# Layer 1's weights all load behind layer 0's inputs, and two queues share the first chunks' stores and loads

### What is the reference?

```python
e = jnp.stack([tbl_0[ids[:, 0]], ..., tbl_38[ids[:, 38]]], axis=1)   # 512 x 39 x 32
hidden = x = e
for i in range(3):                                                   # W0 1521x200, W1 and W2 3900x200
    z = jnp.einsum('bmd,bnd->bmnd', x, hidden).reshape(B, -1, D)
    cur = jax.nn.relu(jnp.einsum('bcd,co->bod', z, Ws[i]) + bs[i][None, :, None])
    if i != 2:
        hidden, direct = cur[:, :100, :], cur[:, 100:, :]
    else:
        direct = cur
    finals.append(direct)
z = jnp.sum(jnp.concatenate(finals, axis=1), axis=-1)                # 512 x 400
h = jnp.concatenate([z, dense_ctx], axis=1)
h = jnp.maximum(h @ W_top1 + b_top1, 0.0)
h = jnp.maximum(h @ W_top2 + b_top2, 0.0)
y = h @ W_top3
```

### What was edited?

Before, ScalarE's queue loads piece 0 of layer 1's weights at the start and piece 1 behind chunk 0's pairs, and they are split behind units 1 and 2. After, SyncE's queue loads piece 0 behind the last pairs and piece 1 behind the first `hidden`, and the pieces are split behind units 9 and 10, with pieces 2 to 4 behind 11 to 13 as before. Chunk 0's `x_own` and second part are loaded by SyncE's queue and its first part by ScalarE's. ScalarE's queue stores chunk 1 ahead of the first unit, chunk 2 behind unit 0's `z_hi` and chunk 3 behind unit 1's; SyncE's stores chunks 4 to 7, each ahead of the loads of the chunk before it.

```diff
--- before.py
+++ after.py
@@ -139,14 +139,13 @@
 assert PASSES[0] == (0, 0) and PASS_OF[1, 0] not in HALVED and PASS_OF[2, 0] not in HALVED
 
 
-EARLY_PIECES = 2
+STORED_BY_ACT = {0: 2, 1: 3}
 
 
 LO_FIRST = (END_UNIT[0] - 1,)
 
 
-SPLIT_BEHIND = {FIRST_UNIT[PASS_OF[1, 0]] - 1 + n: FIRST_PIECE[1] + n for n in range(EARLY_PIECES, LAYER_PIECES)}
-SPLIT_BEHIND |= {1 + n: FIRST_PIECE[1] + n for n in range(EARLY_PIECES)}
+SPLIT_BEHIND = {FIRST_UNIT[PASS_OF[1, 0]] - 1 + n: FIRST_PIECE[1] + n for n in range(LAYER_PIECES)}
 W2_PASSES = [PASS_OF[1, CHUNKS - LAYER_PIECES + n] for n in range(LAYER_PIECES)]
 SPLIT_BEHIND |= {FIRST_UNIT[p] + 2: FIRST_PIECE[2] + n for n, p in enumerate(W2_PASSES)}
 
@@ -281,16 +280,22 @@
             engine.dma_start(mirror[0:PAIR_ROWS, first:first + count], w0_mirror[:, first:first + count]
                              ).then_inc(mirror_loaded[n], 16)
 
-        def load_pairs(engine, c):
-            slot, p = c % PAIR_SLOTS, PASS_OF[0, c]
+        def wait_rows(engine, c):
             if c >= PAIR_SLOTS:
 
                 engine.wait_ge(products_made, END_UNIT[PASS_OF[0, c - PAIR_SLOTS]])
             engine.wait_ge(x_stored[c], 16 * (2 if c else GATHERS))
+
+        def load_own(engine, c):
+            slot = c % PAIR_SLOTS
             engine.dma_start(x_own[slot][0:PAIR_ROWS],
                          x_rows[c, 0:FIELDS, :].unsqueeze(1).to_broadcast([FIELDS, TURNS, CHUNK])
                          ).then_inc(pairs_loaded[slot][0], 16)
-            for part, (start, count) in enumerate(units_of(p)):
+
+        def load_partners(engine, c, parts):
+            slot, p = c % PAIR_SLOTS, PASS_OF[0, c]
+            for part in parts:
+                start, count = units_of(p)[part]
 
                 first = x_rows[c, start:start + count, :]
                 partners = bass.AP(tensor=first.tensor, offset=first.offset,
@@ -298,6 +303,21 @@
                 engine.dma_start(pairs[slot][0:PAIR_ROWS, start:start + count].rearrange("p i s -> p (i s)"), partners
                              ).then_inc(pairs_loaded[slot][part], 16)
 
+        def load_pairs(engine, c):
+            wait_rows(engine, c)
+            load_own(engine, c)
+            load_partners(engine, c, range(len(units_of(PASS_OF[0, c]))))
+
+        def store_rows(engine, c, first, count, row):
+            rows = x_rows[c, row:row + count * GATHER_FIELDS, :].rearrange("f (b d) -> (f b) d", d=DIM)
+            engine.dma_start(rows.rearrange("(q r) d -> r q d", r=GATHER),
+                             gathered[0:GATHER, c, first:first + count]).then_inc(x_stored[c], 16)
+
+        def store_x(engine, c):
+            engine.wait_ge(gathered_chunk[c], 16 * GATHERS)
+            store_rows(engine, c, 0, GATHERS, 0)
+            store_rows(engine, c, 0, REPEATED_GATHERS, FIELDS)
+
         def turned(p):
             return mix[p % BANK_SLOTS][0:HIDDEN, :, 0:CHUNK]
 
@@ -311,30 +331,18 @@
 
         @block.sync
         def _(sp):
-            def store_x(c):
-
-
-                def store(first, count, row):
-                    rows = x_rows[c, row:row + count * GATHER_FIELDS, :].rearrange("f (b d) -> (f b) d", d=DIM)
-                    sp.dma_start(rows.rearrange("(q r) d -> r q d", r=GATHER),
-                                 gathered[0:GATHER, c, first:first + count]).then_inc(x_stored[c], 16)
-
-                if c > 0:
-                    sp.wait_ge(gathered_chunk[c], 16 * GATHERS)
-                    store(0, GATHERS, 0)
-                    store(0, REPEATED_GATHERS, FIELDS)
-                    return
+            def store_first():
                 for q in range(GATHERS):
                     sp.wait_ge(gathered_first[q], 16)
                     if q < REPEATED_GATHERS:
 
-                        first = x_rows[c, q * GATHER_FIELDS, :]
+                        first = x_rows[0, q * GATHER_FIELDS, :]
                         rows = bass.AP(tensor=first.tensor, offset=first.offset,
                                        ap=[[DIM, GATHER], [FIELDS * CHUNK, 2], [1, DIM]])
-                        sp.dma_start(rows, gathered[0:GATHER, c, q:q + 1].to_broadcast([GATHER, 2, DIM])
-                                     ).then_inc(x_stored[c], 16)
+                        sp.dma_start(rows, gathered[0:GATHER, 0, q:q + 1].to_broadcast([GATHER, 2, DIM])
+                                     ).then_inc(x_stored[0], 16)
                     else:
-                        store(q, 1, q * GATHER_FIELDS)
+                        store_rows(sp, 0, q, 1, q * GATHER_FIELDS)
 
             def load_hidden(g, grid, part):
                 p, slot = GRID_PASSES[g], g % GRID_SLOTS
@@ -376,17 +384,19 @@
 
             sp.dma_start(all_ids[0:GATHER], ids).then_inc(ids_loaded, 16)
             load_mirror(sp, W0_PIECES - 1)
-            store_x(0)
-            store_x(1)
-            load_pairs(sp, 1)
-            store_x(2)
-            for c in range(2, CHUNKS):
-                if c + 1 < CHUNKS:
-                    store_x(c + 1)
+            store_first()
+            wait_rows(sp, 0)
+            load_own(sp, 0)
+            load_partners(sp, 0, [1])
+            for c in range(1, CHUNKS):
+                if max(STORED_BY_ACT.values()) < c + 1 < CHUNKS:
+                    store_x(sp, c + 1)
                 load_pairs(sp, c)
+            load_raw(sp, FIRST_PIECE[1])
             load_fields(0, 0, 0, UNIT, 0)
             wait_stored(0)
             load_hidden(0, 0, 0)
+            load_raw(sp, FIRST_PIECE[1] + 1)
             load_fields(0, 0, UNIT, FIELD_TILES[0] - UNIT, 1)
             load_raw(sp, FIRST_PIECE[1] + 2)
             load_raw(sp, FIRST_PIECE[1] + 3)
@@ -513,14 +523,15 @@
                     load_mirror(act, n)
             for tile, source in [(ident[:], identity), (bias[0:HIDDEN], biases), (top1_bias[:], b_top1)]:
                 act.dma_start(tile, source).then_inc(small_loaded, 16)
-            load_raw(act, FIRST_PIECE[1])
             for n in range(W0_PIECES):
                 split_hi(n)
-            load_pairs(act, 0)
-            for n in range(1, EARLY_PIECES):
-                load_raw(act, FIRST_PIECE[1] + n)
+            wait_rows(act, 0)
+            load_partners(act, 0, [0])
+            store_x(act, 1)
             for k in range(len(UNITS)):
                 make_hi(k)
+                if k in STORED_BY_ACT:
+                    store_x(act, STORED_BY_ACT[k])
                 p, n = UNITS[k][0], k - FIRST_UNIT[UNITS[k][0]]
                 if PASSES[p][0] == 1 and n in (1, 2):
                     sum_layer0(PASSES[p][1], n - 1)
@@ -630,7 +641,6 @@
             for k in range(len(UNITS)):
                 if k in LO_FIRST:
                     make_lo(k)
-                    split_lo(SPLIT_BEHIND[k])
                 if k + 1 < len(UNITS):
                     make_products(k + 1)
                 if k not in LO_FIRST:
```

### What did one profiled run look like?

One profiled execution on the slowest core, in us unless ns is written; L12 is line 12 of the kernel. 1 busy time (PEld: TensorE's weight loads), 2 busy tenths in 40 slices (PEclk: granted clock), 3 DMA queues, 4 the chain that ended last, 5 costly groups with the idle time before them and its releaser, 6 DMA issues.

```text
span 387.3 us, 6023 instructions; the slowest of 8 cores (381.8 to 387.3 us)
## 1 busy us (share of the span) xinstructions
PE 349.0 (90%) x2359; PEld 344.4 (89%) x2359; DVE 340.7 (88%) x228; ACT 232.3 (60%) x639; POOL 28.4 (7%) x29
## 2 busy tenths in 40 slices
PE   0046699898999999999999999999999999999997
PEld 0046689897999999999999999999999999999997
DVE  1265788899999999999999999999999999999952
ACT  1133455493758495858685747476666666766652
POOL 4888000000000000000000000000000000000000
PEclk9999699999999999999999999999999999999999
DMA  6485769997749685858575474899282828360000
GB/s 191 88 238 139 230 193 260 274 260 245 171 117 233 180 203 145 224 158 201 160 187 169 125 181 112 214 212 255 61 248 56 227 67 216 97 186 2 0 2 0
DMA packets 24022, 63.21 MB, mean 163 GB/s; under 512 B 7337, under 2 KB 12877, under 8 KB 23891
## 3 DMA queue, kind: packets, MB, share of 16 engines
q1 hardware_dynamic: 20001, 57.49, 55.5%
q10 hardware_dynamic: 3226, 5.03, 4.5%
q0 software_dynamic: 768, 0.32, 0.7%
HBM read 60.66 MB, written 2.17 MB: 162 GB/s over the span
## 4 chain that ended last, share of the span: by engine, by line
PE 75%; DMA 12%; DVE 6%; SPq 3%; issue 2%; POOL 2%; ACT 0%; ACTq 0%
PE mix L687 70%; DMA x_rows<-gathered 7%; DMA hidden<-hidden_rows 3%; DVE z_lo L617 3%; DVE z L611 2%; PE mix L727 2%; POOL gathered L431 2%; SPq L298 1%; SPq L290 1%; DVE w_split L578 1%; DMA all_ids<-ids 1%; SPq L319 1%; PE mix L706 1%; DMA gathered<-table,table_rows 1%; PE mix L740 0%
## 5 line engine op out<-in xcount | busy, mean ns | idle before, releaser
L687 PE MATMUL mix<-w_split,z_hi 126*128 126x400 f32 (+2 forms) x1094 | 220.4, 351 | 25.0 <-ACT z_hi L453 25.0
L687 PEld LDWEIGHTS mix<-w_split,z_hi 126*128 126x128 f32 (+2 forms) x1094 | 197.0, 191 | 25.0 <-issue 24.9
L453 ACT ACTIVATE z_hi<-z 126x1792 fp32r<-126x1792 f32 (+5 forms) x91 | 136.9, 1505 | 97.6 <-DVE z L611 97.6
L617 DVE TENSOR_TENSOR z_lo<-z,z_hi 126x1792 fp32r<-126x1792 f32 (+5 forms) x91 | 161.4, 1775 | 0.1
L611 DVE TENSOR_TENSOR z<-fields,hidden 126x1792 f32<-126x1792 f32 (+3 forms) x81 | 145.1, 1791 | 7.4 <-PE mix L687 5.2
L687 PEld LDWEIGHTS mix<-w_split,z_lo 126*128 126x128 f32 (+2 forms) x1094 | 135.8, 193 | 15.1 <-DVE z_lo L617 14.9
L687 PE MATMUL mix<-w_split,z_lo 126*128 126x200 f32 (+2 forms) x1094 | 137.7, 276 | 11.3 <-DVE z_lo L617 11.3
L504 ACT ACTIVATE mix<-mix,bias 100x32 f32<-100x32 f32 x176 | 45.5, 261 | 0.0
L504 ACT ACTIVATION_READ_ACCUMULATOR mix<-mix,bias 100x1 f32 x176 | 37.1, 211 | 0.0
L460 ACT ACTIVATE copied<-mix 128x400 f32<-128x400 f32 x23 | 11.6, 505 | 36.6 <-PE mix L687 24.5
L611 DVE TENSOR_TENSOR z<-pairs,x_own 117x1792 f32<-117x1792 f32 (+2 forms) x10 | 16.6, 1657 | 18.3 <-DMA pairs<-x_rows 18.3
(11 more groups left out here) (33 smaller groups left out, 33.4 us busy)
## 6 DMA issues: line engine op xcount, KB each, us to landing
fields<-x_rows SPq DMA_DIRECT2D x16, 882.0 KB
fields<-x_rows SPq DMA_DIRECT2D x16, 756.0 KB
fields<-x_rows SPq DMA_DIRECT2D x16, 640.0 KB, 12.1
pairs<-x_rows SPq DMA_DIRECT2D x6, 819.0 KB
hidden<-hidden_rows SPq DMA_DIRECT2D x16, 252.0 KB
w_raw<-w SPq DMA_DIRECT2D x3, 700.0 KB, 13.8
hidden<-hidden_rows SPq DMA_DIRECT2D x16, 128.0 KB, 10.2
w_raw<-w SPq DMA_DIRECT2D x3, 600.0 KB, 14.3
```

What stands on the lines that cost most here:

```text
L453: act.activation(z_hi[k % Z_SLOTS][area(k)], z[k % Z_SLOTS][area(k)], ACT.Copy).then_inc(hi_made, 1)
L617: dve.tensor_tensor(z_lo[k % Z_SLOTS][area(k)], z[k % Z_SLOTS][area(k)], z_hi[k % Z_SLOTS][area(k)].bitcast(F32), ALU.subtract).then_inc(l ...
L687: mm = pe.matmul(place[:, b, 0:len(halves) * MIX], part[k % Z_SLOTS][rows, i, P * b:P * (b + 1)], w[layer][rows, halves[0]:halves[-1] + 1, ...
```

### How fast was the old version?

| | |
|---|---|
| time, median of 3 runs | 389.91 us (389.76 to 391.11) |
| the profiled execution's own time | 389.12 us |
| its span, slowest core (the cores: 381.8 to 387.3) | 387.3 us |
| TensorE busy | 349.0 us, 90% |
| VectorE busy | 340.7 us, 88% |
| ScalarE busy | 232.3 us, 60% |
| GpSimd busy | 28.4 us, 7% |
| GB/s over the span | 163 |

### Faster or slower?

New time over old: 1.0066, so slower.

| | before | after |
|---|---|---|
| time, median of 6 runs each | 389.79 us (389.06 to 391.11) | 392.48 us (391.36 to 393.25) |
| ratio | 1 | 1.0066, 95% interval 1.0046 to 1.0087 |
| span of the profiled execution, slowest core | 387.3 us | 389.5 us |
| the cores' spans | 381.8 to 387.3 us | 384.8 to 389.5 us |

The account below looks back on a forecast made before the run. Bound by its inputs' DMAs up to about 70 us, then by VectorE until TensorE takes over at 96.24 us. Terms -4 + 3 + 3 = +2 us gave 391.9 us, range 388.0 to 395.0 us.

Parts of the forecast that it names:

- The splits on VectorE's path: Layer 1: two splits of 1.62 and 1.40 us, free before, now stand where VectorE never waits; 3.0 us more.
- The 700 KB ahead of the first hidden: Before layer 1: piece 0's bytes stand ahead of the first hidden load and at 232 GB/s cost 3.0 us.
- Layer 0's lead: Layer 0: chunk 2's store lands earlier on ScalarE's queue, and all later chunks come about 4 us earlier.
- all later chunks would keep their rhythm: Layer 0, behind chunk 2: later chunks keep their spacing and so each come about 4 us earlier, an estimate.
- Chunk 2 itself: Layer 0: its store, issued at about 23 us on ScalarE's queue, lands at about 26.5 us, before about 30.6.
- layer 1 does not start 1 us earlier: Start of layer 1: the prediction had it only about 1 us earlier, after the 700 KB's 3.0 us.
- The way to the other side: Layer 0 gives 6 us, 700 KB cost 1, splits 3: 388 us; chance of faster by over 0.5% 0.17.

### Why was the prediction right, and where a term of it was off?

The prediction said 391.9 us, slower by 2 us, as the sum of three terms: 4 us won in layer 0, 3 us lost to 700 KB of weights ahead of layer 1's first hidden load, 3 us lost to two splits on VectorE's path. Measured were 392.48 against 389.79 us, slower by 2.7 us (ratio 1.0066, 1.0046 to 1.0087). The two costs were rightly seen. That the total came so near is in part luck: the gain was forecast well too large, the 700 KB somewhat too dear, and one wait was left out.

**The main cause: late weights, for two reasons that add.** The kernel before, changed only so that the first two pieces of layer 1's weights load and split late, takes 393.30 us, ratio 1.0103. The changed kernel with those two pieces loaded and split early again, and only the sharing of the two queues kept, takes 389.15 us, ratio 0.9989 (0.9964 to 1.0015), which is the time before. So the weights lose the time. The queues, once the weights are late, seem to give some of it back: the ratio falls from 1.0103 to 1.0066, though the two intervals overlap (1.0070 to 1.0137 and 1.0046 to 1.0087).

**The splits on VectorE's path, forecast at 3.0 us: 2.85 us.** The prediction held that two splits of 1.62 and 1.40 us were free where they stood, ahead of a wait, and are paid where they stand now. From layer 1's first product to the last break in which TensorE waits before the final layers it is 26.15 or 26.16 us on every core before. With the two pieces loaded early and split late it is 28.99 or 29.00 on seven of eight cores, with both early again 26.15 or 26.16 on seven of eight. And when the two remainders were made on GpSimd, which held up VectorE by 5.37 us there on one core, the stretch was 31.53 us on it. That the splits were free where they stood is less sure: in the changed kernel with both pieces loaded early, splitting them early too shortened the mean of the cores' spans by 1.75 us (385.78 to 384.03, nine executions each), so about 1 us was paid in layer 0. In the kernel before this was not tested by itself. All else being equal the end moves by what VectorE loses in this stretch.

**The 700 KB ahead of the first hidden, forecast at 3.0 us: 2.6 to 3.0 us.** The weights' part alone, on the kernel before, raises VectorE's wait for the first hidden from 1.16 to 3.80 us (mean of the cores) with layer 0's last product in its old place. Taking the 700 KB from ahead of the hidden load in the changed kernel lowers it from 3.49 to 0.52. In the change as a whole the wait rose by 2.33 us. With the 700 KB behind the hidden load the time stays at 392.43 us, as the second product's fields then come late: the DMA engines are full in that stretch (share 1.02, 261 GB/s), and the order of the queue only says who waits. The Trainium skill, "DMA: Bandwidth & Descriptors", section "Queues, rings and completion order", says that each DMA engine consumes the descriptors of one issuing engine's queue in ring order; these two runs agree with it, by 2.64 and 2.97 us.

**Layer 0's lead, forecast at 4 us on all later chunks: 2.3 us, and less in two repeats.** This is the term that was mis-sized. On core 7, from which the prediction took its lines, chunk 7's product did come 4.0 us earlier (60.18 in place of 64.15 us). But core 7 was the slowest core before, and the mean over the cores moved from 61.53 to 59.21. Two more kernels have the same layer 0 as the changed one, that with piece 0 behind the hidden load and that with the remainders on GpSimd. Their means are 60.43 and 60.13, a lead of 1.1 and 1.4 us.

The step that failed is that all later chunks would keep their rhythm behind chunk 2. Chunk 2 itself did better than forecast: on core 7 its store was issued at 19.90 us, forecast at about 23, and its inputs were requested at 23.48 us in place of 30.60. Its product came 5.6 us earlier as the mean (32.59 in place of 38.22). But chunk 3's inputs were requested at 33.56 us on core 7, before at 33.44, and as the mean only 0.5 us earlier (32.41 in place of 32.92); its product came 2.4 us earlier (40.45 in place of 42.88). Ahead of that request SyncE's queue has chunk 4's store, which waits until GpSimd has gathered chunk 4's rows. It was issued at 32.22 us on core 7, before at 32.29. On seven of the eight cores chunk 3's request followed 0.84 to 0.95 us behind this store. On core 7 alone it was 1.34 us: chunk 3's own store, issued at 24.20 us right behind the end of its gather (24.18), took 9.01 us to land. And for the last chunk the chain of waits runs through GpSimd's gathers alone on six of the eight cores of the changed kernel (core 0: issued at 38.45 us, landed 5.84 us later, stored at 44.31), before on three. Core 7, from which the prediction was made, is bound by stores in both. Where the trace has every event, chunk 4's gather landed at 31.0 to 31.7 us in the changed kernel (three cores), 0.01 or 0.02 us ahead of its store's issue; before it landed at 28.5 to 30.2 us (four cores), 1.2 to 3.8 us ahead of it. So the gathers, whose instructions the change does not touch and for which the prediction had no term, cap the lead from chunk 3 on.

Whether the lead needs both parts of the change is not settled. With the weights late alone chunk 7 came at 61.47 us, with the queues shared alone at 61.83, with both at 59.21 to 60.43. But the first two are one execution each, and their mean spans over all executions leave room for a gain of about 1 us in each.

**So layer 1 does not start 1 us earlier.** Its first product is at 67.27 us as the mean of the cores, before at 67.13. On core 7 alone it was 1.5 us earlier.

**Not in the sum:** layer 1's second product now waits for its fields, by 0.38 us as the mean and 0.86 us on core 7, since 600 KB of piece 1 stand ahead of them. For core 7: 1.53 us won by the first product, 3.79 us lost behind it, together 2.26; its span grew by 2.2 us. For the mean core (the stretch behind the first product grew by 3.33 us, of which 2.85 are the splits and 0.38 this wait): 0.14 + 3.33 = 3.5 us, and the mean span grew from 384.3 to 387.8. The time follows the slowest core and moved 2.7 us.

**The way to the other side** was that layer 0 gives 6 us and the 700 KB cost 1. Neither came: layer 0 gave 1.1 to 2.3 us, and the 700 KB cost 2.3 to 3.0.

**Not the clock.** The changed kernel's granted clocks are lower (0.978 to 0.991 by core, before 0.991 to 0.994), but TensorE waits for VectorE once more at 98.50 us, behind the dips, and from such a last break to the end it is 291.0 to 291.1 us on every core of before and after. Core 6 of the changed kernel had a granted clock of 1.00 from 66 to 100 us, and its stretch from layer 1's first product to that break was the longest of the eight, 30.13 us. So the lower clock is not the reason for the time.

### What carries over to other kernels?

Before moving a small piece of work, ask of the engine that carries it whether it waits there: 3 us of VectorE's time cost about 1 us or nothing ahead of a wait and nearly all of their length behind the last one. Before carrying one chunk's gain over to those behind it, look for what else they wait for: here GpSimd's gathers came no sooner. Look for a stretch whose length is the same on all cores while its start varies; what comes ahead of it and what lies within it can then be priced apart. A forecast by the lines of one core, above all the slowest, should be held against the mean of the cores before it is carried over to all chunks.

### What did the runs show of the hardware beyond that?

**GpSimd holds up VectorE.** With the remainders of the two pieces made on GpSimd the changed kernel took 393.93 us. While GpSimd subtracted two tiles in SBUF for 3.19 and 3.79 us, VectorE's product and remainder of two SBUF tiles took 4.85 and 4.56 us in place of 2.02, so each ended about one normal duration after GpSimd's end (69.21 + 3.19 + 2.02 = 74.42, seen 74.29). The Trainium skill, "SBUF — State Buffer", section "Who interferes with whom", says that a VectorE operation with two inputs in SBUF and a GpSimd operation that reads SBUF exclude each other for a whole instruction, whichever starts first; by that rule, the trace agrees, and GpSimd was no place for this work. I had named the risk before the run and not counted it.

**A lower clock behind a break, and once it did cost.** In the changed kernel with the two pieces loaded and split early again, core 0's TensorE waited 1.98 us up to 74.06 and then ran without another break. Windows of that core, with busy us of PE, PEld, DVE, ACT and POOL, clock, DMA share and GB/s:

```profile
70.00:77.00 7.00, 5.02 (x26) 4.69 (x24) 6.96 (x5) 2.57 (x4) 0.00 (x0) 0.79 0.99 271
77.00:82.00 5.00, 5.00 (x22) 4.96 (x21) 4.32 (x4) 3.69 (x11) 0.00 (x0) 0.61 0.96 257
82.00:97.00 15.00, 15.00 (x105) 14.69 (x103) 15.00 (x11) 10.23 (x19) 0.00 (x0) 1.00 0.71 212
```

The granted clock was 0.79 and 0.61 of full speed, a mix of the two levels 1.2 and 2.4 GHz, and back at 1.00 from 82 us on. Here TensorE did not catch up before VectorE did: the core's span, less the 291.0 us from the last break to the end on other cores and less the start of layer 1's first product, is 388.1 - 291.0 - 70.0 = 27.1 us in place of 26.15, so about 0.9 us. On core 7 of the kernel before, a break of 1.14 us in the same place left the clock at 1.00; in the changed kernel one of 1.89 us was followed by a mean of 0.76 from 72 to 79 us, and there it cost nothing, as VectorE was the later of the two. On core 6 of the changed kernel breaks of 1.52 and 1.90 us left it at 1.00, so the length of the break alone does not tell.
